# Two mixtures of experts inside a fused GNN kernel: slots by scattered copies, or by tables of rows

## The chip, the cores and the metric

One core of a Trainium2 chip runs the whole program. The metric is the device time of one execution in microseconds; lower is better. The kernel before took 1054.46 us, the median of three runs (1050.37 to 1054.78).

## The reference, cut to what matters

The program is a chain of eight layers on 625 rows of 256 numbers, each `x = x + layer(layernorm(x))`. Four are graph layers, four are feed-forward layers. Two of the latter, the second and the sixth, are mixtures of experts with two experts for each row:

```python
gate = x @ Wg + bg                       # 8 experts in the first mixture, 16 in the second
vals, idx = top_k(gate, 2)
h = gelu(x @ W1[e] + b1[e])              # 256 -> 512; relu in the second mixture
y = h @ W2[e] + b2[e]                    # 512 -> 256
out = sum over the two chosen e of weight * y    # weight 1, or a softmax of vals in the second
```

Only the chosen experts have to be computed. The second mixture ends in a layer norm with gamma and beta. Counted with the reference on its inputs, the 1250 choices fall on the experts of the first mixture as 14, 114, 104, 186, 53, 211, 248 and 320, and on those of the second as 55, 107, 93, 125, 92, 1, 6, 178, 95, 18, 21, 91, 335, 10, 23 and 0.

## The kernel before, in words

The rows lie as five tiles of 125 partitions (`NT` = 5, `P` = 125). A mixture sorts its 1250 choices into blocks of 128 slots (`BS`), each block with one expert, and a loop runs over bodies of three blocks (`UB`). The steps of a mixture, in the function `experts` of each engine:

1. Routing. TensorE makes the gate scores (L849), VectorE finds the two best of each row (L1582 to L1591), makes one-hots of them, ten instructions (L1606), and their sum `chosen` (L1608). TensorE counts with ones and triangular matrices, how many earlier rows chose each expert (L1005, L1004, L1007). VectorE turns counts into blocks (`blocks`, at least one for each expert, L1615), into the expert of each block and the number of bodies (`bexi`), and into a slot for each choice (`slot`, L1652), and then sets the semaphore `routed`. In the first mixture TensorE has 30 transposes of the graph matrices (`transposed_counts`, L958 and L965) between the gate scores and the counting; ScalarE copies them out.
2. Dispatch. GpSimd scatters the rows of XN into a DRAM tensor of slots (`moe_slots`), ten indirect DMAs of 125 rows (L545). Beside it TensorE and VectorE add the weighted second bias: `GW` transposed, multiplied with `B2` (L1024), added to the residual (L1666).
3. The loop. SyncE loads for each of the three blocks 512 KB of W1, 128 KB of slots and 512 KB of W2 (L458, L465, L471), each as soon as its buffer is free. TensorE transposes the block (L1033), VectorE copies it out as `XBT` (L1679), TensorE makes the hidden values (L1044), ScalarE applies the activation (L711), TensorE makes the outputs (L1055), VectorE copies them into `YB` (L1685) and ScalarE stores `YB` into the slots, at the end of its part of the body (L716).
4. Collection. When the last store has landed, GpSimd gathers each row's two results, ten indirect DMAs (L555). VectorE adds them tile by tile (L1698), between the statistics of the next layer norm.

The order on every engine is the order in which the code is written; semaphores are the only thing between engines. The empty slots have to be zero: earlier in the program, while 160 indirect gathers for the first graph layer run on GpSimd (L576), SyncE issues 54 stores of a zero tile into both slot tensors (`zero_block`, L427) between its weight loads.

Of the kernel before, what the change touches and what calls it, by code (L numbers as in the profile page):

```python
# [5 lines left out]
F32 = mybir.dt.float32  # L6
BF16 = mybir.dt.bfloat16
F16 = mybir.dt.float16
# [6 lines left out]
N = 625  # L15
D = 256
# [17 lines left out]
MAXB = 27  # L34
NODES = 255
# [31 lines left out]
def build(nc, a, out, stop=99):  # L67
    v, pe, act, pool, sp = nc.vector, nc.tensor, nc.scalar, nc.gpsimd, nc.sync
    tables = [nc.dram_tensor(f"relation_table{layer}", (R * N, D), F32).ap() for layer in range(2)]

    slots = {tag: nc.dram_tensor(tag + "slots", (MAXB * BS, D), F32).ap() for tag in ("moe0_", "moe2_")}

# [3 lines left out]
    with ExitStack() as ctx:  # L76
# [86 lines left out]
        slot = sb("slot", [P, 2, NT], I32)  # L163
        bexi = sb("bexi", [1, MAXB + 2], I32)
        zrow = sb("zrow", [128, D])
# [56 lines left out]
        bodies = view(13800, [1, MAXB // UB])  # L222

# [117 lines left out]
        def mixture_bodies(eng, second):  # L341

            n = eng.value_load(bexi[0:1, MAXB:MAXB + 1], min_val=1, max_val=MAXB // UB)
            before = eng.value_load(bexi[0:1, MAXB + 1:MAXB + 2], min_val=1, max_val=MAXB // UB) if second else 0
            return n, before

        def block_expert(eng, i, b, second):
            return eng.value_load(bexi[0:1, bass.ds(i * UB + b, 1)], min_val=0, max_val=(E2 if second else E0) - 1)

# [24 lines left out]
        def _(_sp):  # L374
# [50 lines left out]
            def zero_block(tag, b):  # L425

                sp.dma_start(slots[tag].rearrange("(b p) d -> b p d", p=BS)[b], zrow[:]).then_inc(sem("slots_zeroed"), 16)  # L427

            if stop > 0:

                sp.wait_ge(sem("bd_zeroed"), 1)
                for layer in range(2):
                    weights = (later, reused)[layer]
                    for c in range(CH):
# [3 lines left out]
                        if c % 2 == 0 and c // 2 < MAXB:  # L438
                            zero_block(("moe0_", "moe2_")[layer], c // 2)
# [4 lines left out]
            def experts(tag, second, w1, w2, b2):  # L444
                w2v = a[w2].rearrange("e (m p) n -> e p m n", p=128)
                w1v = a[w1].rearrange("e (p k) h -> e p k h", k=KD)
                xv = slots[tag].rearrange("(b p) d -> b p d", p=BS)

                sp.wait_ge(sem("routed"), second + 1)
                sp.dma_start(B2[0:(E2 if second else E0), :], a[b2]).then_inc(sem("b2_in"), 16)  # L450
                n, before = mixture_bodies(sp, second)
                with sp.Fori(0, n) as i:
# [8 lines left out]
                    def load_tokens(b):  # L461

                        sp.wait_ge(sem(f"xb_free{b}"), i + before + 1)
                        sp.wait_ge(sem("dispatched"), 16 * 2 * NT * (second + 1))
                        sp.dma_start(XB[:, b].rearrange("p (e d) -> p e d", e=1),  # L465
                                     xv[bass.ds(i * UB + b, 1)].rearrange("e p d -> p e d")).then_inc(sem(f"x_block_in{b}"), 16)

# [8 lines left out]
                    load_tokens(0)  # L476
# [1542 lines left out]
```

## Time and profile before

| | us |
|---|---|
| median of three runs | 1054.46 |
| the profiled execution | 1051.87 |
| its span | 1050.1 |
| first mixture, gate scores to first expert matmul | 357.0 to 396.4 |
| first mixture, five bodies | 396.4 to 459.7 |
| its collection, to the next layer's first product | 459.7 to 485.0 |
| second mixture, gate scores to first expert matmul | 647.7 to 687.5 |
| second mixture, seven bodies | 687.5 to 772.8 |
| its collection and two layer norms | 772.8 to 808.9 |

TensorE is busy for 80% of the span, VectorE for 45%, ScalarE for 24%, GpSimd for 25%. The chain of waits, the list of what released what from the end backwards, goes through TensorE for 58% of the span and through GpSimd for 11%. In the stretches before and behind the bodies of a mixture TensorE is mostly idle; those are the stretches in which shares over the whole span say nothing, so they are read by the chain and by windows. "Landing" is the time from an issue to the arrival of its last byte. "issue" in a chain is time in which an engine waited for nothing that the profile shows.

### The profile page before, as it was taken

What the parts mean: (1) busy time and instruction counts of PE and PEld (TensorE: products, weight loads), DVE (VectorE), ACT (ScalarE), POOL (GpSimd) and SP (SyncE); (2) the same over time, 40 slices, a digit from 0 to 9 for tenths busy, and PEclk for the clock granted to TensorE, in tenths of its full rate; (3) what the DMA queues carried; (4) which work ended last, traced back from release to release, by engine and by line L of the source; (5) the groups of instructions that cost most, each with busy time, mean ns of one, the idle gap of its engine ahead of it and who ended that gap; (6) DMA issues with size and microseconds to landing.
All of it is one profiled execution on the core that took longest, in us unless ns stands there. A gap on an engine that the chain in (4) does not pass through costs nothing.

```text
span 1050.1 us, 17816 instructions
## 1 busy us (share of the span) xinstructions
PE 837.4 (80%) x4353; PEld 694.5 (66%) x4353; DVE 475.8 (45%) x1381; ACT 247.5 (24%) x715; POOL 264.9 (25%) x255
## 2 busy tenths in 40 slices
PE   4959999889999829946997686289943869899997
PEld 3748887767896718845874465178832656688886
DVE  5028653256555541125658435312226452255554
ACT  2315321279871203320012121023221111000000
POOL 2048877158887040031000000400030002000000
PEclk9969999999999858986998888589975969899999
DMA  6966656356543039930000000389930000599995
GB/s 185 221 171 170 159 133 155 99 139 177 128 112 86 8 90 311 310 114 24 1 1 1 0 1 1 113 292 320 326 105 19 1 0 24 176 295 303 307 314 176
DMA packets 121048, 146.15 MB, mean 139 GB/s; under 512 B 38330, under 2 KB 87161, under 8 KB 121005
## 3 DMA queue, kind: packets, MB, share of 16 engines
q1 hardware_dynamic: 66299, 82.34, 25.0%
q0 software_dynamic: 27104, 27.77, 11.3%
q10 hardware_dynamic: 27602, 35.54, 10.6%
q8 instruction: 18, 0.29, 0.1%
q14 instruction: 25, 0.20, 0.1%
HBM read 119.49 MB, written 25.88 MB: 138 GB/s over the span
## 4 chain that ended last, share of the span: by engine, by line
PE 58%; POOL 11%; DVE 10%; issue 7%; DMA 6%; ACT 3%; DVEq 3%; ACTq 1%; SPq 0%; POOLq 0%; PEldq 0%
PE PS L849 22%; POOL arena L576 7%; PE PS L1055 6%; PE PS L1044 6%; PE PS L895 5%; PE PS L905 4%; PE PS L1073 4%; POOL arena L555 2%; POOL moe_slots L545 2%; DMA relation_table<-arena 1%; DMA arena<-in_L_ffn_w2s 1%; PE PS L1272 1%; DVE bst L1368 1%; DMA moe_slots<-XN,slot 1%; PE PS L1151 1%
## 5 line engine op out<-in xcount | busy, mean ns | idle before, releaser
L576 POOL DMA_INDIRECT arena<-relation_table,GI x160 | 195.8, 1224 | 136.9 <-issue 136.9
L849 PE MATMUL PS<-arena,XT 128*125 128x256 f32 x768 | 172.7, 387 | 9.7 <-DMA arena<-in_L_ffn_w2s 5.0
L849 PEld LDWEIGHTS PS<-arena,XT 128*125 128x125 f32 x768 | 146.6, 192 | 35.3 <-issue 12.3
L895 PE MATMUL PS<-arena 125*125 125x313 bf16 x720 | 127.7, 305 | 8.9 <-ACT arena L671 6.1
L1533 DVE TENSOR_SCALAR arena<-io,EF 125x625 bf16<-125x625 f16 x180 | 78.2, 435 | 73.6 <-PE PS L905 31.3
L895 PEld LDWEIGHTS PS<-arena 125*125 125x125 bf16 x720 | 90.2, 138 | 29.9 <-ACT arena L671 12.6
L1984 DVE SCALAR_TENSOR_TENSOR arena<-PS,arena 125x256 f32<-125x256 f32 x152 | 73.7, 485 | 69.7 <-PE PS L849 64.8
L905 PE MATMUL PS<-arena 125*125 x360 | 100.3, 394 | 3.1 <-DVE arena L1539 1.9
L671 ACT ACTIVATE arena<-arena,WP 125x125 bf16<-125x125 f32 x270 | 84.8, 391 | 16.3 <-DVE arena L1535 14.9
L545 POOL DMA_INDIRECT moe_slots<-XN,slot x20 | 23.8, 1192 | 226.5 <-DVEq L1653 221.0
L1044 PE MATMUL PS<-arena 128*128 128x128 f32 x576 | 75.0, 286 | 5.2 <-DVE arena L1679 5.2
L1044 PEld LDWEIGHTS PS<-arena 128*128 128x128 f32 x576 | 71.7, 200 | 8.4 <-issue 7.7
L849 PE MATMUL PS<-later_w,XT 128*125 128x256 f32 (+2 forms) x280 | 71.5, 413 | 5.0 <-ACT XT L645 4.0
L905 PEld LDWEIGHTS PS<-arena 125*125 125x125 f32 x360 | 58.7, 187 | 19.6 <-issue 15.3
L555 POOL DMA_INDIRECT arena<-moe_slots,slot x20 | 24.3, 1215 | 174.8 <-issue 174.8
L1055 PE MATMUL PS<-arena 128*128 128x256 f32 x288 | 66.5, 381 | 0.5 <-ACT arena L711 0.3
L849 PEld LDWEIGHTS PS<-later_w,XT 128*125 128x125 f32 x280 | 54.4, 198 | 16.8 <-issue 7.2
L711 ACT ACTIVATE arena<-PS,b1T 128x128 f32<-128x128 f32 x144 | 40.7, 372 | 105.3 <-PE PS L1044 72.8
L836 PE MATMUL PS<-ident,XN 125*128 125x125 f32 x56 | 12.8, 342 | 61.5 <-DVE XN L1360 60.2
L1073 PE MATMUL PS<-arena,graph 125*125 125x256 f32 x250 | 56.0, 381 | 3.9 <-DVE arena L1884 2.1
L1055 PEld LDWEIGHTS PS<-arena 128*128 128x128 f32 x288 | 52.9, 190 | 7.5 <-ACT arena L711 1.3
L615 ACT ACTIVATE std<-mv,eps 125x1 f32<-125x1 f32 x45 | 13.2, 294 | 188.9 <-DVE mv L1370 188.9
(381 smaller groups left out, 958.4 us busy)
## 6 DMA issues: line engine op xcount, KB each, us to landing
arena<-in_L_ffn_w SPq DMA_DIRECT2D x42, 512.0 KB, 6.1
arena<-in_L_ffn_w2s SPq DMA_DIRECT2D x76, 256.0 KB, 4.1
arena<-in_L_ffn_w2s ACTq DMA_DIRECT2D x76, 256.0 KB, 4.0
arena<-in_L_ffn_W SPq DMA_DIRECT2D x30, 512.0 KB, 5.4
relation_table<-arena ACTq DMA_DIRECT2D x40, 240.0 KB
moe_slots<-zrow SPq DMA_DIRECT2D x54, 128.0 KB
arena<-moe_slots SPq DMA_DIRECT2D x36, 128.0 KB, 4.2
moe_slots<-arena ACTq DMA_DIRECT2D x36, 128.0 KB, 5.5
```

What stands on the lines that cost most here:

```text
L545: pool.indirect_dma_start(out=slots[tag], out_offset=bass.IndirectOffsetOnAxis(ap=slot[:, k, t:t + 1], axis=0), in_=XN[:, t, :], in_offset ...
L555: pool.indirect_dma_start(out=YG[:, k, t, :], out_offset=None, in_=slots[tag], in_offset=bass.IndirectOffsetOnAxis(ap=slot[:, k, t:t + 1], ...
L576: pool.indirect_dma_start(out=MSG[:, c, :], out_offset=None, in_=tables[layer], in_offset=bass.IndirectOffsetOnAxis(ap=GI[:, c:c + 1], axi ...
L671: last = act.activation(OHB[:, b, i, 0:P], OHF[:, b, :], ACT.Copy, scale=WP3[:, i, bass.ds(c + b, 1)])
L849: last = pe.matmul(dst, XT[:, k, rows(t)], w[:, k, :] if n is None else w[:, k, n], start=start and k == 0, stop=stop_ and k == KD - 1, sk ...
L895: last = pe.matmul(PS[0:P, bank, 0:c1 - c0], OHB[:, b, i, 0:P], OHS[:, b, c0:c1], start=False, stop=False, skip_group_check=True)
L905: return pe.matmul(acc, OHF[:, b, :], MSG[:, bass.ds(c, 1), :], start=False, stop=False, skip_group_check=True)
L1044: last = pe.matmul(hidden_slot(b, m), W1[:, b, k, m * 128:m * 128 + 128], XBT[:, b, k, :], start=(k == 0), stop=(k == KD - 1), skip_group_ ...
L1055: last = pe.matmul(PS[:, 5 + b, 0:D], HT[:, b, m, :], W2[:, b, m, :], start=(m == 0), stop=(m == MH - 1))
L1073: last = pe.matmul(dst, mat[:, j, rows(i)], rhs(j), start=(j == 0), stop=stop_ and j == NT - 1, skip_group_check=True)
L1533: v.tensor_scalar(OHS[:, b, 0:N], io16[:], EF[:, 0, col], None, ALU.is_equal)
L1984: v.scalar_tensor_tensor(out=own, in0=PS[0:P, u, 0:D], scalar=CL[:, t, bass.ds(i * TU + u, 1)], in1=own, op0=ALU.mult, op1=ALU.add).then_i ...
```

## The change

The slot tensor and its zero stores go. In its place stand a table `token_of` (for each slot of a block, which row it holds), a table `target_of` (where its result goes), a DRAM copy of XN (`token_rows`) and a DRAM tensor of results by choice (`expert_rows`).

- SyncE stores XN into `token_rows` as its tiles are normalised, ten DMAs, and loads B2 before it waits for `routed`.
- VectorE makes the one-hots in one instruction, sets `routed` before the slots are known, then makes one-hots of each choice's block and of its place in the block; TensorE multiplies them, ten matmuls of 60 columns, into both tables.
- GpSimd gathers the first three blocks by columns of `token_of`. In the loop it gathers the next body's three blocks and scatters the three results straight to `expert_rows`. The column of a block is copied by VectorE into `staged` first. In the first mixture three more gathers into YB set the counts of `y_stored`.
- SyncE waits for the gather of the third block (`x_block_in2`) before it loads W1 of the third block and W2 of the second and third.
- The results are read back by plain DMAs, from SyncE (tiles 0, 2, 4) and ScalarE (1, 3).
- The transposes of the graph matrices move behind the counting; ScalarE copies `GWT`; the second bias and the rest of the degree arithmetic move behind the loop.
- An expert that nobody chose gets no block. The number of bodies is read with a lower limit of 4.

```diff
-                        if c % 2 == 0 and c // 2 < MAXB:
-                            zero_block(("moe0_", "moe2_")[layer], c // 2)
...
+                for t in range(NT):
+                    sp.wait_ge(sem("xn_ready"), NT * fi + t + 1)
+                    for p0, p1 in ((0, SPLIT), (SPLIT, P)):
+                        sp.dma_start(rows[p0:p1, t], XN[p0:p1, t, :]).then_inc(sem("rows_stored"), 16)
...
                     load_w1(0)
                     load_w1(1)
-                    load_tokens(0)
-                    load_tokens(1)
                     load_w2(0)
-                    load_tokens(2)
+                    sp.wait_ge(sem("x_block_in2"), (i + before) * 16 + 16)
                     load_w1(2)
                     load_w2(1)
                     load_w2(2)
+                collect_rows(sp, tag, n + before, (0, 2, 4))
...
+                with pool.Fori(0, n - 1) as i:
+                    for b in range(UB):
+                        pool.wait_ge(sem("index_staged"), (i + before) * UB + b + 1)
+                        pool.sem_inc(sem("seen"), 1)
+                        gather(staged[:, 0, b:b + 1], b)
+                    for b in range(UB):
+                        pool.wait_ge(sem(f"y_out{b}"), i + before + 2)
+                        pool.sem_inc(sem("seen"), 1)
+                        scatter(b)
...
-                    for b in range(UB):
-                        act.wait_ge(sem(f"y_out{b}"), i + before + 2)
-                        act.dma_start(yv[bass.ds(i * UB + b, 1)].rearrange("e p d -> p e d"),
-                                      YB[:, b].rearrange("p (e d) -> p e d", e=1)).then_inc(sem(f"y_stored{b}"), 16)
+                collect_rows(act, tag, n + before, (1, 3))
...
-                v.tensor_scalar(blocks[:, 0, 0:ne], blocksi[:, 0:ne], 1.0, None, ALU.max)
+                v.tensor_copy(blocks[:, 0, 0:ne], blocksi[:, 0:ne])
...
+                for i in range(2 * NT):
+                    v.tensor_scalar(in_row[:, i, :], io16[:, 0:BS], slot_mod[:, i:i + 1], None, ALU.is_equal).then_inc(sem("slot_one_hots"), 1)
+                v.wait_ge(sem("table_mm"), second + 1)
+                v.tensor_copy(token_of, PS[:, 5, 0:TABLE])
+                v.drain().then_inc(sem("block_tables"), 1)
...
                 def tokens(i, b):
                     v.wait_ge(sem(f"xb_free{b}"), i + before + 2)
+                    v.tensor_copy(staged[:, 0, b:b + 1], token_of[:, bass.ds(i * UB + (UB + b), 1)]).then_inc(sem("index_staged"), 1)
                     v.tensor_copy(XBT[:, b], PS[:, b % 2, 0:2 * BS].rearrange("p (k n) -> p k n", k=KD)).then_inc(sem("xbt"), 1)
 
                 def outputs(i, b):
 
+                    v.wait_ge(sem(f"y_stored{b}"), (i + before) * 16 + 16)
+                    v.tensor_copy(staged[:, 1, b:b + 1], target_of[:, bass.ds(i * UB + b, 1)])
                     v.wait_ge(sem(f"w2_free{b}"), i + before + 2)
-                    v.wait_ge(sem(f"y_stored{b}"), (i + before) * 16 + 16)
                     v.tensor_copy(YB[:, b, :], PS[:, 5 + b, 0:D]).then_inc(sem(f"y_out{b}"), 1)
```

How the instructions stand now, at the places that the prediction speaks of. On GpSimd, around the first mixture, before:

```order
L545 DMA moe_slots<-XN,slot 3456x256 x10
L343 TENSOR_LOAD bexi
L343 ISA x2
L551 ISA
L555 DMA arena<-moe_slots,slot 125x256 x10
```

and in the changed kernel, where `arena` in the first rows is XB, then YB (L576), and in the last row YB:

```order
L558 DMA arena<-moe_token_rows,arena 128x256 x3
L576 DMA arena<-moe_token_rows,arena 128x256 x3
L579 UNCONDITIONAL_BRANCH
L579 ISA
L558 DMA arena<-moe_token_rows,arena 128x256
L582 REGISTER_ALU
L558 DMA arena<-moe_token_rows,arena 128x256
L582 REGISTER_ALU
L558 DMA arena<-moe_token_rows,arena 128x256
L587 REGISTER_ALU
L563 DMA moe_expert_rows<-arena 5090x256 x3
```

Ten indirect DMAs stood ahead of the loop and ten behind it; now three (six in the first mixture) stand ahead of it, six in each body, and the last three scatters behind it.

On TensorE, from the gate scores of the first mixture into its counting, before:

```order
L849 MATMUL PS<-wg,XT 125x8 x10
L958 MATMUL PS<-ident,graph 64x125 x5
L965 MATMUL PS<-ident,graph 125x125 x25
L1005 MATMUL PS<-chosen,upper_b 125x8
L1004 MATMUL PS<-chosen,ones_b 125x8
L1005 MATMUL PS<-chosen,upper_b 125x8
L1004 MATMUL PS<-chosen,ones_b 125x8 x2
```

and in the changed kernel, from the end of the counting to the last instruction ahead of the loop's set-up:

```order
L1039 MATMUL PS<-chosen,upper_b 125x8
L1038 MATMUL PS<-chosen,ones_b 125x8 x4
L1039 MATMUL PS<-chosen,upper_b 125x8
L1041 MATMUL PS<-chosen,ones_b 125x8 x5
L1046 MATMUL PS<-ident,arena 8x125 x5
L995 MATMUL PS<-ident,graph 64x125 x5
L1002 MATMUL PS<-ident,graph 125x125 x25
L1053 MATMUL PS<-arena 128x60 x10
```

The counting no longer stands behind the transposes of the graph matrices; the ten table products do.

On VectorE, from the slots' sums to the end of the routing, before:

```order
L1639 TENSOR_TENSOR place<-PS,blocks 125x5x8
L1642 CAST bexi<-arena 1x27
L1644 CAST bexi<-arena 1x1
L1645 TENSOR_TENSOR place<-place,one_hot 125x5x8
L1647 TENSOR_TENSOR place<-place,one_hot 125x5x8
L1650 TENSOR_REDUCE slotf<-place 125x5 x2
L1652 CAST slot<-slotf 125x10
```

and in the changed kernel, from the first instruction behind `routed` to the last one-hot:

```order
L1697 TENSOR_TENSOR place<-arena,one_hot 125x10x8
L1699 TENSOR_REDUCE slotf<-place 125x10
L1701 CAST slot<-slotf 125x10
L1703 TENSOR_SCALAR arena<-slot 125x10
L1705 CAST arena<-arena 125x10
L1707 SCALAR_TENSOR_TENSOR arena<-arena,slotf 125x10
L1708 TENSOR_TENSOR arena<-ioleaf,arena 125x300
L1711 TENSOR_TENSOR arena<-rows_of,arena 125x10
L1712 TENSOR_TENSOR arena<-arena,rows_of 125x10x30
L1714 TENSOR_TENSOR arena<-arena 125x10x30
L1717 TENSOR_SCALAR arena<-io,arena 125x128 x10
```

The slots are no longer the end of the routing; the instructions from L1703 on stand between them and the first block's transfer.

## Rows read from the trace of the kernel before

**Rows 1.** Windows: us, busy per engine, PE clock, DMA share, GB/s

```profile
357.00:395.10 38.10, 17.60 (x85) 14.88 (x85) 15.36 (x79) 4.56 (x13) 11.92 (x10) 0.54 0.23 68
395.10:459.70 64.60, 61.52 (x390) 55.93 (x390) 12.22 (x30) 23.09 (x65) 0.00 (x0) 0.96 0.87 283
646.00:686.00 40.00, 11.45 (x59) 8.71 (x59) 13.97 (x79) 2.42 (x4) 11.92 (x10) 0.55 0.27 81
686.00:772.80 86.80, 83.05 (x546) 76.61 (x546) 17.13 (x43) 24.01 (x84) 0.00 (x0) 0.97 0.91 301
```

**Rows 2.** Chain, first mixture: start us, length us, what

```profile
357.00 4.34 PE PS L849 x20
...
369.73 0.17 DVE blocksi L1611
...
374.61 0.92 issue
...
389.01 3.82 DMA moe_slots<-XN,slot
393.04 2.05 DMA arena<-moe_slots
...
396.44 3.77 PE PS L1044 x16
...
446.84 0.44 DVE arena L1685
...
459.25 0.44 DVE arena L1685
```

**Rows 3.** Chain, second mixture, same columns

```profile
647.65 2.34 PE PS L849 x20
...
651.78 0.16 DVE gidf L1591
...
654.61 0.25 DVE chosen L1608
...
657.24 0.17 DVE blocksi L1611
...
661.01 0.17 DVE arena L1638
...
677.57 6.33 DMA moe_slots<-XN,slot
...
687.52 3.65 PE PS L1044 x16
...
748.73 0.43 DVE arena L1679
...
760.75 0.43 DVE arena L1679
```

**Rows 4.** The page, costliest groups and DMA issues: count, busy and mean ns; KB, us

```profile
L576 POOL DMA_INDIRECT arena<-relation_table,GI x160 | 195.8, 1224 | 136.9 <-issue 136.9
...
arena<-moe_slots SPq DMA_DIRECT2D x36, 128.0 KB, 4.2
```

**Rows 5.** Timeline, end of the first mixture: start us, us, engine, line

```profile
468.30 1.05 DVE L1698 SCALAR_TENSOR_TENSOR X<-arena,gwt,X 125x256 f32<-125x256 f32 x2 [8.63 <-DMA arena<-moe_slots,slot]
...
480.35 1.04 DVE L1698 SCALAR_TENSOR_TENSOR X<-arena,gwt,X 125x256 f32<-125x256 f32 x2 [0.59 <-DMA arena<-moe_slots,slot]
...
482.70 0.41 DVE L1360 TENSOR_SCALAR XN<-X,mv,rstd 125x256 f32<-125x256 f32 x1
```

**Rows 6.** Line L545, first mixture only

```profile
DMA to landing us min/median/max: 3.6/3.8/5.6
```

**Rows 7.** Line L545, second mixture only

```profile
DMA to landing us min/median/max: 3.8/4.3/6.3
```

**Rows 8.** Line L458, both mixtures

```profile
DMA to landing us min/median/max: 3.6/4.6/7.3
```

**Rows 9.** Timeline, VectorE in the first gather stage

```profile
84.10 0.24 DVE L1536 TENSOR_SCALAR arena<-io,EF 125x125 bf16<-125x125 f16 x1
```

More of the change, by code:

```diff
@@ L550, in experts, with gather @@
-                for b in range(UB):
-                    pool.wait_ge(sem(f"y_stored{b}"), (n + before) * 16 + 16)
-                pool.sem_inc(sem("seen"), 1)
-                for t in range(NT):
-                    for k in range(2):
-                        pool.indirect_dma_start(
-                            out=YG[:, k, t, :], out_offset=None, in_=slots[tag],
-                            in_offset=bass.IndirectOffsetOnAxis(ap=slot[:, k, t:t + 1], axis=0)).then_inc(sem(f"collected{t}"), 16)
+                def gather(rows, b):
+                    pool.indirect_dma_start(
+                        out=XB[:, b, :], out_offset=None, in_=token_rows[tag],
+                        in_offset=bass.IndirectOffsetOnAxis(ap=rows, axis=0)).then_inc(sem(f"x_block_in{b}"), 16)
@@ L559, in _ @@
+                for b in range(UB):
+                    pool.wait_ge(sem(f"y_out{b}"), n + before + 1)
+                    pool.sem_inc(sem("seen"), 1)
+                    scatter(b)
             if stop > 0:
@@ L996, in experts @@
                 last.then_inc(sem("route_mm"), 1)
-                if not second:
-                    transposed_counts()
                 pe.wait_ge(sem("chosen"), second + 1)
@@ L1008, in experts @@
                 last.then_inc(sem("route_mm"), 1)
+                pe.wait_ge(sem("bias_operands"), 2 * second + 1)
+                for t in range(NT):
+                    last = pe.transpose(PS[0:ne, 7 if t < NT - 1 else 4, rows(t % 4)], GW[:, t, 0:ne], ident[0:P, 0:P])
+                last.then_inc(sem("bias_mm"), 1)
+                if not second:
+                    transposed_counts()
+                for i in range(2 * NT):
+                    pe.wait_ge(sem("slot_one_hots"), 2 * NT * second + i + 1)
+                    last = pe.matmul(PS[:, 5, 0:2 * TABLE], in_row[:, i, :], block_rows[:, i].rearrange("p j b -> p (j b)"),
+                                     start=(i == 0), stop=(i == 2 * NT - 1), skip_group_check=True)
+                last.then_inc(sem("table_mm"), 1)
+                pe.wait_ge(sem("bias_operands"), 2 * second + 2)
                 pe.wait_ge(sem("routed"), second + 1)
@@ L1068, in experts @@
                     outputs(i, 2)
+                pe.wait_ge(sem("b2_in"), 16 * (second + 1))
+                for t in range(NT):
+                    pe.matmul(PS[0:P, t, 0:D], GWT[0:ne, rows(t)], B2[0:ne, :], start=True, stop=True).then_inc(sem("bias_mm"), 1)
             def spmm(mat, rhs, i, dst, stop_=True):
@@ L1693, in experts @@
                     outputs(i, 2)
+                if not second:
+                    degree_scales()
+                for t in range(NT):
+                    v.wait_ge(sem("bias_mm"), (NT + 1) * second + 2 + t)
+                    v.tensor_tensor(total[:, t, :], PS[0:P, t, 0:D], base[:, t, :], ALU.add)
+                v.drain()
             def collect(t, second, acc):
```

164 lines of the change are left out of this document (96 added, 68 removed).

## The prediction

> **What bounds the kernel now.** I read the windows by stage first, then the chain of waits inside the two mixtures, then the landing times of the transfers. The windows show two kinds of stretch [rows 1]. In the bodies of both mixtures TensorE is busy for 61.5 of 64.6 and 83.1 of 86.8 us, at a granted clock of 0.96 and 0.97, with a DMA share of 0.87 and 0.91: TensorE is the bound and the transfers stand close behind it. In the heads (38.1 and 40.0 us) TensorE is busy for 17.6 and 11.5 us and the clock is 0.54 and 0.55, that is, the lower of its two levels.
>
> The chain says what the heads wait for. In the first mixture the gate products end at 361.3 (357.00 + 4.34), the counting is read by VectorE only at 369.73, the slots are there at 374.6, then come GpSimd's ten scatters up to the last at 389.01, 3.82 until it lands, 2.05 for the first block load, and the first expert matmul starts at 396.44 [rows 2]. In the second the gate products end at 650.0 (647.65 + 2.34), the counting is read at 657.24, the last scatter lands 6.33 after 677.57, and the expert matmuls start at 687.52 [rows 3]. Behind the bodies the last copy into YB ends at 459.7, the first collected tile is added at 468.30 and the last at 480.35 [rows 2, 5]. A body lasts 12.41 in the first mixture (446.84 to 459.25) and 12.02 in the second (748.73 to 760.75) [rows 2, 3]. There are 36 block loads, so 12 bodies, three blocks each [rows 4]. Everything below is priced on these pieces.
>
> **One body fewer.** Rounding the choices of the reference's inputs up to blocks of 128 gives 13 blocks in the first mixture either way, so 5 bodies. In the second it gives 18, and the old "at least one block for each expert" makes it 19, since one expert of the 16 is chosen by nobody. 19 blocks are 7 bodies, 18 are 6. 5 and 7 are the 12 of the trace. So one body goes: -12.0 [rows 3]. The count with the smallest distance to a multiple of 128 is 125, so rounding in the gate can't bring a block back easily.
>
> **The head of the second mixture.** The ten one-hots between `gidf` (651.78) and `chosen` (654.61) and the softmax ahead of them become one instruction and one sum: 2.83 becomes about 0.6 (two small operations with a drain, 0.17 to 0.25 each, and a start), so -2.2 [rows 3]. The counting is read at 655.0 instead of 657.24. `routed` comes after the cast at 661.01 and one sum, 4.2 behind the counting, so at 659.3. Behind it stand eight steps with a drain. Between 657.24 and 661.01 lie nine such steps in 3.77, two of them of 432 elements, so 0.42 a step as a top and 0.17, the shortest duration, as a floor; with 0.36 the eight cost 2.9 (1.4 to 3.4). Ten one-hots of 128 elements: one of 125 elements takes 0.24 alone [rows 9] and less behind another; I take 1.6 (up to 2.4). The last table product, the copy and its drain: 0.7. Sum 5.2, so the tables stand at 664.5. GpSimd starts 0.92 after a semaphore [rows 2] and needs 1.51 for one indirect DMA (1.21 to 1.22 and 0.3 between them; ten took 13.5 from the first start to the last). The second gather starts at 666.9. The rows show no gather in this stretch, but scatters of the same size beside the same W1 loads and parameter loads: 3.8 to 6.3, median 4.3 [rows 7]; I take 5.0. TensorE needs the first two blocks before its first hidden product, the second lands at 671.9, and transposes take 0.6: 672.5 instead of 687.52, -15.0 (-12.5 to -16.5). W1 is issued some 5 us behind `routed`, at about 665, and lands 3.6 to 7.3 later [rows 8], in time at the median and level with the blocks at the worst.
>
> **The head of the first mixture.** Here the transposes of the graph matrices leave the path: the counting is read 8.4 behind the gate products, against 7.25 in the second mixture, where none stand in between [rows 2, 3]. Now 7.25, less the 2.2 for the one-hots and about 0.3 for fewer experts, is 4.7, so 366.0 instead of 369.73. The transposes of about 7 us now stand ahead of the table products: 366.0, 0.9 for the transposed weights, 7.0, and the ten products (0.7 to 1.5), about 375; VectorE's chain alone would give 366.0 + 3.5 + 5.2 = 374.7. I take 375.3 for the tables. The second gather starts 2.43 later, lands 5.0 later (3.6 to 5.6 for scatters beside the first W1 loads [rows 6]) and the first expert matmul starts at 383.3 instead of 396.44: -13.1 (-11 to -15). VectorE's degree sums of some 4.5 us, which stood beside the scatters, fit before the first block. W1 is freed by TensorE behind the table products, at 375, and lands by 380 (382.3 at the worst).
>
> **The held-back transfers.** SyncE's wait for the third gather has behind it W1 of block three and W2 of blocks two and three, and all loads of the next body. In the first body the third gather lands 1.5 after the second; W1 of block three issued then lands 4.6 later (3.6 to 7.3 [rows 8]), about 5.5 after the first hidden product starts, and is needed about 7.5 after it. At the worst that is a stall of 0.7 in each mixture. In later bodies GpSimd does the last scatter of the body before, three gathers and two scatters: with a cycle of 6 x 1.51 = 9.1 it has 3 to spare in 12. The third gather starts some 5 after the first hidden product, lands by 11, and W1 of block three is needed at 19.5. I take 0. If this cover is gone, a body gets as long as its DMA work with a gap: share 0.91 of 12.0 is 10.9 [rows 1], and 3 us of idle queue make 14, +2.
>
> **In the bodies.** VectorE copies a column of one element for each partition ahead of `XBT`, which is what TensorE waits for: 0.07 (a step without drain) to 0.42, I take 0.15, times 11: +1.7. ScalarE no longer waits for YB and issues three stores at the body's end, which is where the first mixture loses 0.39 against the second (12.41 against 12.02); 0.2 to 0.4 over 5 bodies: -1.2. Together +0.5.
>
> **A rule against the change.** GpSimd's indirect DMAs move out of stretches where VectorE is idle or adds, into bodies where it copies. The trace has 160 of them beside VectorE's one-hots at 1.224 us each [rows 4]; ten to the mixture, in a quiet stretch, took 1.2. By that, nothing. The Trainium skill, "SBUF — State Buffer", in the section "Who interferes with whom", says that a VectorE copy in a two-port mode locks GpSimd out of a shared port for the whole instruction, so that it can't write descriptors. By it a body's six DMAs would wait for at most VectorE's busy time. By the rows that is 17.1 us in seven bodies [rows 1], 2.4 a body: 9.1 + 2.4 = 11.5, still below 12.0, so the sum stays as it is.
>
> **The tails.** From the end of YB (459.7) to the first added tile it was 8.6 [rows 2, 5]: store, wake, gather. Now it is wake 0.92, a scatter of 3.8 to 4.3 [rows 6, 7], and a plain load, 2.05 for 128 KB [rows 2], a bit more for 250 KB, with an issue: 7.6. The bias sums and degree scales (five operations of a tile at about 0.41 [rows 5] and 1.0, behind five products) end before that. Then the tiles came every 3.01, GpSimd's two gathers; now they come by VectorE's own pace, from 480.35 to the end of the norm at 483.1 [rows 5], 2.76 at most, and the first has no norm ahead. The last tile starts at about 7.6 + 10.0 instead of 20.7: -3.0 (-1 to -5), twice: -6.0.
>
> **The zero stores.** 54 issues of 128 KB go from SyncE, where between them it only waits for gathers. The gathers run at GpSimd's own pace; 0.02 of their mean 1.224 would be 3 us over 160. I take 0 (0 to -3).
>
> **Sum.** -12.0 - 15.0 - 13.1 + 0.5 - 6.0 = -45.6. The profiled execution took 1051.87 (span 1050.1): 1006.3. The median of the runs is 2.6 above it, the lowest 1.5 below; I forecast 1006.
>
> **Rivals.**
> - *The held transfers stall.* For it: 0.91 of the DMA time is used in the bodies. Against: about 8 us between landing and need in later bodies. +2 in each of 11 bodies: 1028. If only the first bodies stall, it is 1 or 2, inside the forecast.
> - *The seventh body stays* (a choice falls to the empty expert, or the count is not what I make it): +12.2, 1018.
> - *Lean heads.* The gathers land in 4.0 and a head's 0.7 of copy is shorter, the tails give 4.5 each, the zero stores give 3: 1006 - 2 - 3 - 3, and 1 or 2 for the higher clock after a shorter idle stretch: 997.
> - *GpSimd becomes the bound in the bodies*, the slower side. Six indirect DMAs a body, each with a wait and a small increment. It decides from (12.0 + 45.6/11)/6 = 2.7 us a DMA with its gap, against 1.51. At 3.3 a body lasts 19.8: +7.8 x 11 = 86, 1092. Against it: GpSimd's gathers of the first layers hold 1.224 behind waits of their own [rows 4]. For it: a woken GpSimd needs 0.92, and if each of the six paid that, it would be 6 x 2.13 = 12.8 a body, +0.8 x 11 = 9, 1015.
> - *The change doesn't do what it says*: the gathers are bound to routing just as the scatters were. Then only the missing body and the tails count: 1034.
>
> **How the numbers follow.** Forecast 0.62 (1000 to 1013 by itself); lean heads 0.11; seventh body or woken DMAs 0.12; stalls 0.09; heads that give little 0.03; GpSimd bound 0.03. Range 994 to 1020 leaves out about 0.17. About 0.5% is what a measurement of this kernel tells from no change; all but the last case are far outside it. Faster 0.96, same 0.01, slower 0.03.
>
> **What would show it.** The profile after has 33 block gathers for the loop, 528 hidden and 264 output matmul rows instead of 576 and 288, 12.1 to 12.3 between equal instructions of two bodies, GpSimd with six indirect DMAs in each body at 1.2 and idle time between them, 25 to 26 us from the gate products' start to the first expert matmul in both mixtures, and under 18 from the last YB copy to the last collected tile. The prediction is wrong if bodies exceed 13, if TensorE waits for W1 of block three, or if VectorE's step from `routed` to the tables takes over 8.

## The result: 1016.8 us, 37 us faster, and the profile after

The changed kernel took 1016.78 us (median of 4, 1015.08 to 1019.87) against 1053.24 for the kernel before (1050.37 to 1054.78) beside it: ratio 0.966, 95% interval 0.9627 to 0.9693. The forecast was 1006 with a range of 994 to 1020: inside the range, 10.8 too low. The profiled execution took 1016.42, its span 1014.5.

The windows by stage, as [rows 1] of before; the columns are the same:

```profile
359.30:385.20 25.90, 14.33 (x89) 11.96 (x89) 14.40 (x72) 5.38 (x15) 5.71 (x6) 0.65 0.30 93
385.20:447.50 62.30, 59.49 (x389) 54.98 (x390) 13.57 (x60) 22.97 (x65) 25.25 (x26) 0.98 0.87 282
447.50:468.30 20.80, 5.25 (x19) 2.86 (x18) 12.79 (x41) 3.69 (x8) 0.98 (x2) 0.54 0.29 75
632.00:658.20 26.20, 9.28 (x60) 7.21 (x60) 12.74 (x73) 2.10 (x4) 2.90 (x3) 0.53 0.29 95
658.20:737.20 79.00, 71.08 (x468) 65.29 (x468) 16.50 (x70) 20.52 (x72) 31.09 (x32) 0.98 0.87 274
737.20:769.00 31.80, 5.17 (x19) 2.79 (x18) 23.35 (x67) 5.17 (x13) 0.97 (x1) 0.53 0.20 49
```

The bodies look as they did (clock 0.98, DMA share 0.87), and now GpSimd is at work in them. The heads shrank; the second keeps the lower clock (0.53), the first has 0.65, a mean of both levels. The page's groups show the count of work:

```profile
L612 POOL DMA_INDIRECT arena<-relation_table,GI x160 | 196.5, 1228 | 138.2 <-issue 138.2
...
L558 POOL DMA_INDIRECT arena<-moe_token_rows,arena x33 | 31.7, 960 | 253.2 <-DVEq L1720 235.3
...
L1081 PE MATMUL PS<-arena 128*128 128x128 f32 x528 | 67.9, 284 | 8.4 <-DVE arena L1736 6.7
```

528 hidden matmuls are 11 bodies, where [rows 4] had 12 (36 block loads). Cut at the same places, the two profiled spans give:

| stretch | before | after | difference | forecast |
|---|---|---|---|---|
| start to the first gate products | 357.0 | 359.3 | +2.3 | 0 |
| first head, to the first expert matmul | 39.4 | 25.9 | -13.5 | -13.1 |
| first mixture, end of its head to the next layer's product | 88.5 | 83.1 | -5.4 | -3.0, bodies about 0 |
| middle | 162.7 | 163.7 | +1.0 | 0 |
| second head | 39.9 | 26.2 | -13.7 | -15.0 |
| second mixture's bodies, to the last YB | 85.3 | 79.0 | -6.3 | -12.0, bodies +0.5 |
| its tail | 36.1 | 31.9 | -4.2 | -3.0 |
| tree stage, to the last output scatter's issue | 235.1 | 234.4 | -0.7 | 0 |
| from there to the end of the span | 6.1 | 11.1 | +5.0 | 0 |
| sum | 1050.1 | 1014.5 | -35.6 | -45.6 |

Two rows carry the miss: the second mixture's bodies lack 5.2 of the 11.5 forecast for them, and the end grew by 5.0. The chain of waits of the second mixture, from the tables to the second body (start us, length us, what; `arena<-moe_token_rows` is the gather of a block, answering to the scatter in [rows 3]):

```profile
648.05 1.71 PE PS L1053 x10
...
649.78 0.19 DVE arena L1719
...
650.05 0.76 issue
650.81 0.73 POOL arena L558
...
652.10 0.97 POOL arena L558
...
653.38 5.79 DMA arena<-moe_token_rows,arena
...
659.32 0.34 SPq L481
...
659.75 0.38 SPq L487
...
660.23 13.21 DMA arena<-in_L_ffn_w
...
673.56 2.00 PE PS L1092 x8
...
676.15 0.12 DVE arena L1735
676.28 0.37 DVE arena L1736
...
676.77 2.05 PE PS L1081 x16
```

The head went as drawn: table products, copy, a wake of 0.76, gathers. Then the third gather lands, 5.79 behind its issue, and only there does SyncE issue W1 of block three (L481) and W2 of blocks two and three (L487). The last of these lands 13.21 later, and TensorE waits for it at 673.56. The first body lasts 18.58 (658.19 to 676.77) where the steady ones last 12.22 and the first body of the kernel before took 13.66. TensorE waits for all three of the held loads, first for W1 of block three, then for W2 of block two and of block three (timeline: start us, us, engine, line, in brackets the idle time ahead and what ended it):

```profile
666.96 2.05 PE L1081 MATMUL PS<-arena 128*128 128x128 f32 x16 [1.73 <-DMA arena<-in_L_ffn_w]
...
670.61 1.99 PE L1092 MATMUL PS<-arena 128*128 128x256 f32 x8 [1.60 <-DMA arena<-in_L_ffn_w]
...
673.56 1.99 PE L1092 MATMUL PS<-arena 128*128 128x256 f32 x8 [0.96 <-DMA arena<-in_L_ffn_w]
```

That is 4.3 us of waiting. The windows show the queues in this stretch, first up to the release, then behind it:

```profile
653.50:659.30 5.80, 2.37 (x9) 1.74 (x10) 0.97 (x4) 0.00 (x0) 1.61 (x2) 0.50 0.39 130
659.30:676.80 17.50, 12.45 (x76) 10.78 (x75) 2.59 (x12) 3.42 (x12) 4.02 (x5) 0.96 0.94 287
```

They carried 130 GB/s for six microseconds (23 GB/s in the last 3.3 of them), and then stood at a share of 0.94. In the first mixture the same wait led to no stall: its first body took 13.57 and the next ones 12.35 (13.1 to 14.7 in the profiles of the variants, 14.1 in the kernel before).

The end is in no chain. It shows on the line of GpSimd's last instruction, which drains the engine when the last output has landed. The lines are of the kernel before and of the changed one (count, ns, start):

```profile
L76 POOLq DRAIN  x1: 1862/1862/1862, 1048.0 to 1048.0; - x1
```

```profile
L77 POOLq DRAIN  x1: 6935/6935/6935, 1007.3 to 1007.3; - x1
```

The columns are minimum, median and maximum in ns. 1.86 became 6.94 us.

### The profile page after: what moved, and what is told of

The parts are those of the page before. It is cut to its first block, busy times and chain, and to the rows that moved or that the text cites. A ratio compares the mean times of both kernels' runs of the same rounds, so it can differ in the third digit from the quotient of the medians.

```text
span 1014.5 us, 17619 instructions
## 1 busy us (share of the span) xinstructions
PE 824.7 (81%) x4295; PEld 681.4 (67%) x4295; DVE 479.4 (47%) x1441; ACT 246.2 (24%) x707; POOL 284.5 (28%) x285
## 3 DMA queue, kind: packets, MB, share of 16 engines
q0 software_dynamic: 25296, 31.65, 12.2%
## 4 chain that ended last, share of the span: by engine, by line
PE 57%; DVE 11%; DMA 9%; POOL 8%; issue 6%; DVEq 3%; ACT 3%; ACTq 0%; SPq 0%; POOLq 0%; PEldq 0%
PE PS L886 22%; POOL arena L612 8%; PE PS L1081 6%; PE PS L932 5%; PE PS L1092 5%; PE PS L942 5%; PE PS L1114 4%; DMA relation_table<-arena 2%; DMA arena<-in_L_ffn_w2s 1%; DVE bst L1409 1%; DMA arena<-in_L_ffn_w 1%; DMA arena<-moe_token_rows,arena 1%; PE PS L1313 1%; DVE XN L1401 1%; PE PS L1192 1%
## 5 line engine op out<-in xcount | busy, mean ns | idle before, releaser
L612 POOL DMA_INDIRECT arena<-relation_table,GI x160 | 196.5, 1228 | 138.2 <-issue 138.2
L558 POOL DMA_INDIRECT arena<-moe_token_rows,arena x33 | 31.7, 960 | 253.2 <-DVEq L1720 235.3
L1081 PE MATMUL PS<-arena 128*128 128x128 f32 x528 | 67.9, 284 | 8.4 <-DVE arena L1736 6.7
L1081 PEld LDWEIGHTS PS<-arena 128*128 128x128 f32 x528 | 64.8, 198 | 11.6 <-issue 11.1
L1092 PE MATMUL PS<-arena 128*128 128x256 f32 x264 | 61.5, 382 | 2.6 <-DMA arena<-in_L_ffn_w 2.6
L1584 DVE TENSOR_SCALAR arena<-io,EF 125x125 f32<-125x125 f16 x102 | 31.4, 322 | 56.5 <-PE PS L942 50.8
L753 ACT ACTIVATE arena<-PS,b1T 128x128 f32<-128x128 f32 x132 | 37.1, 372 | 83.4 <-PE PS L1081 51.5
L1114 PEld LDWEIGHTS PS<-arena,graph 125*125 125x125 f32 x250 | 46.5, 188 | 12.7 <-DVE arena L1949 2.5
L651 ACT ACTIVATE std<-mv,eps 125x1 f32<-125x1 f32 x45 | 13.2, 294 | 171.0 <-DVE mv L1411 171.0
L1092 PEld LDWEIGHTS PS<-arena 128*128 128x128 f32 x264 | 48.4, 190 | 9.1 <-ACT arena L753 1.8
```

The source lines that it names most:

```text
L558: pool.indirect_dma_start(out=XB[:, b, :], out_offset=None, in_=token_rows[tag], in_offset=bass.IndirectOffsetOnAxis(ap=rows, axis=0)).the ...
L612: pool.indirect_dma_start(out=MSG[:, c, :], out_offset=None, in_=tables[layer], in_offset=bass.IndirectOffsetOnAxis(ap=GI[:, c:c + 1], axi ...
L753: act.activation(HT[:, b, m, :], hidden_slot(b, m), func, bias=b1T[:, bass.ds(e * MH + (b1off + m), 1)]).then_inc(sem("hidden"), 1)
L1081: last = pe.matmul(hidden_slot(b, m), W1[:, b, k, m * 128:m * 128 + 128], XBT[:, b, k, :], start=(k == 0), stop=(k == KD - 1), skip_group_ ...
L1092: last = pe.matmul(PS[:, 5 + b, 0:D], HT[:, b, m, :], W2[:, b, m, :], start=(m == 0), stop=(m == MH - 1))
L1114: last = pe.matmul(dst, mat[:, j, rows(i)], rhs(j), start=(j == 0), stop=stop_ and j == NT - 1, skip_group_check=True)
```

## The experiments

Kernels run together share their runs of the kernel before, and each ratio is to those. Set one holds the control, the kernel without the wait, the late parameters and the extra block; set two the parameters on SyncE, the part alone, the early drain and the forty gathers; set three the rest. No set but the first has the changed kernel itself in it, and its ratio was 0.966 once and 0.968 once; so a variant of the other sets is compared with it through the ratios, and a difference of some 0.005 (5 us) is not shown by them alone. The bodies of a mixture are taken here to the end of the last output matmul, and the tail from there to the next layer's product (32.4 in the changed kernel's second mixture).

**The changed kernel again**, as control.

> The changed kernel once more, unaltered, as the control of this set: about 1016.8 us, ratio to the kernel before 0.966. Its profile answers one open question: in the profiled execution of the changed kernel 11.1 us lay between the issue of the last output scatter (1003.40) and the end of the span (1014.5), against 6.1 us in the kernel before (1043.98 to 1050.1). If that is a property of the kernel, this profile shows 11 us again; if it is chance of one execution, it shows 6 to 7 us and a span of about 1010.

1020.37 us (1016.69 to 1022.01), ratio 0.9682 (0.9654 to 0.9709), span 1014.6. The last drain took 6.935 us to the nanosecond again, and the end 11.0. The 5 us are a property of the kernel. The second mixture's first body was long again, 18.8.

**The wait on the third gather taken out.**

```diff
-                    sp.wait_ge(sem("x_block_in2"), (i + before) * 16 + 16)
```

> The changed kernel without the wait on x_block_in2, so that SyncE issues W1 of block 3 and W2 of blocks 2 and 3 in each body as soon as their buffers are free. Theory 1, the held transfers leave the DMA queues near empty from 653.5 to 659.3 and then late by that much: the first body of the second mixture goes from 18.6 back to 13.7 us, and the time falls by about 4.9, to 1012. In the first mixture, whose first body showed no stall, nothing. Rival, the weights in the queue delay the gathers of the first body: they land 1 to 3 us later, the first expert matmul of each mixture with them, and the gain is 4.9 minus 2 to 6: 1011 to 1018. If the hold-back pays in the later bodies (their gathers land sooner with it), their period grows from 12.35 and 12.22 without it, and the time is above 1017.

1017.62 us, ratio 0.9658 (0.9632 to 0.9684): not to be told from the control's. The profile shows two effects that cancel. The second mixture's first body fell from 18.6 to 14.8, but from the first gather's start to the first expert matmul it took 8.94 instead of 7.3 to 7.4 (the six kernels that have the wait and the parameter loads), and in the first mixture 9.48 where the kernels with the wait have 7.3 to 8.5. The later periods, 12.35 and 12.22, did not move. So the hold-back speeds the gathers of each mixture's start and does nothing afterwards. The chain of waits of this kernel also shows what keeps company with it:

```profile
653.53 13.97 ACTq L727
...
670.03 0.38 ACT arena L752
...
670.45 0.70 PE PS L1091 x2
```

ScalarE's issue of one parameter load (L727, the broadcast of `b1s`) was held for 13.97 us, and the first hidden activation (L752) came only behind it. That made the parameter loads a suspect of their own.

**The parameter loads moved behind ScalarE's collects.**

```diff
                 if not second:
                     degrees()
-                else:
-                    tree_constants()
...
                 collect_rows(act, tag, n + before, (1, 3))
+                if second:
+                    tree_constants()
```

> The changed kernel with ScalarE's loads of the tree stage's parameters (issued 645.61 to 660, beside the first gathers of the second mixture) moved behind the second mixture's bodies. Theory 1 (the hold-back alone starves the first body): nothing in the first body, 1017, or 1 to 3 us more if the parameters are then late for the tree stage. Rival (the parameter loads share the queues with the gathers and the held weights, and they are why the second mixture stalls and the first does not): the gathers' third landing falls from 5.8 to about 4 us, the first body falls from 18.6 to 14 to 15 us, and the time is 1012 to 1014.

1022.01 us, ratio 0.9687 (0.9662 to 0.9711), no better than the control, and yet the rival was right about the place: the first body took 14.27 with the wait still in place, and gather to first expert matmul 5.90. What was won went in the tail, 39.95 instead of 32.4. Its chain:

```profile
738.69 0.61 ACTq L724
...
739.69 5.33 ACTq L726
...
745.45 5.59 ACTq L728
...
751.07 1.28 ACT L651
```

ScalarE sits in its own issues, 5.33 and 5.59, with the square root of the layer norm (L651, its table load first) behind them. During the second of these the DMA engines were nearly idle: a share of 0.15 and 45 GB/s from 745.5 to 751.

**The same loads on SyncE, behind its collects.**

```diff
                 collect_rows(sp, tag, n + before, (0, 2, 4))
+                if second:
+                    sp.dma_start(w1r[:, 0, :], ...)      # and the other four
```

> The changed kernel with the five loads of the tree stage's parameters taken from ScalarE (ahead of the second mixture's bodies) and given to SyncE behind its collects of that mixture, where its queue is idle from about 755 until the tree's weights at 863. With ScalarE's loads moved behind its own collects the second head was 1.2 us shorter and the bodies 4.2 shorter, but the tail 7.6 longer. Theory (the 7.6 were ScalarE's own: the issue of the broadcast load holds the engine that normalises; the stall of the first body came from the parameters and the held weights together): head -1.2, bodies -4.2, tail 0, so about 5.4 less than the changed kernel, 1011 to 1013. Rival (the 7.6 came from the parameters' traffic beside the collects, whoever issues it): the tail is again 5 to 8 longer and the time 1017 to 1021.

1013.44 us, ratio 0.9605 (0.9576 to 0.9634). Head 24.65, first body 14.26, tail 32.6: the first theory in all three places. The 7.6 of the tail were the issuing engine's, not the traffic's: SyncE was held for 5.05 and 5.57 by the same two issues in the same stretch, and nothing waited behind it.

This kernel also shows how the three held loads land when they are released together without the parameter loads beside them. W1 of block three is the first pair of lines, the two W2 are the second (count, issue in ns, start; then landing in us):

```profile
L481 SPq DMA_DIRECT2D arena<-in_L_ffn_w x1: 340/340/340, 660.0 to 660.0; - x1
DMA to landing us min/median/max: 3.4/3.4/3.4
...
L487 SPq DMA_DIRECT2D arena<-in_L_ffn_w x2: 383/419/455, 660.4 to 660.9; - x2
DMA to landing us min/median/max: 4.5/5.5/6.6
```

In the changed kernel W1 landed 7.4 after its issue and the last W2 13.2. Counted from the first expert matmul, W1 was there after 3.1 us here and after 8.6 there; 1.5 of that is the earlier release (0.3 ahead of the matmul against 1.1 behind it), the rest the landing.

**At least one block for each expert.**

```diff
-                v.tensor_copy(blocks[:, 0, 0:ne], blocksi[:, 0:ne])
+                v.tensor_scalar(blocks[:, 0, 0:ne], blocksi[:, 0:ne], 1.0, None, ALU.max)
```

> The changed kernel with at least one block for every expert again, so that the second mixture runs its seventh body. Theory: one body more at 12.2 us, 1029, with the second mixture's L1081 at 616 instructions instead of 528. The rival, that the seventh body's weights were also what crowded the queue elsewhere, would make it more than 13.

1030.52 us, ratio 0.9781 (0.9741 to 0.982) against the control's 0.9682: 10.4 us by the ratios, 10.9 to 11.9 by the profile, where the bodies of the second mixture take 90.4 in place of 78.5 to 79.5 and 12.22 lie between one body and the next. The hidden matmuls number 576, 12 bodies of 48; the 616 of the expectation was a miscount, here and in the next run, which has 528. Its last drain took 7.262.

**The same part alone, on the kernel before** (the two lines above exchanged).

> The kernel before with one part of the change alone: experts without tokens get no block, so that the second mixture runs six bodies and not seven. Prediction: 12.0 us less (one body), ratio 0.9886 +-0.001, with 528 instructions on its first expert matmul line in place of 616. The rival, that the seventh body was hidden in part behind the reads of the slots, gives less than 10. GpSimd's last drain stays at 1.86.

1040.34 us, ratio 0.9875 (0.9854 to 0.9895); the bodies of the second mixture fell from 84.9 to 72.9 and no other stretch moved by over 0.5. 13.2 us by the ratio, 12.0 by the profile; a body costs about the same in either kernel, and little beside its own length. The drain stayed at 1.862.

**A drain of GpSimd in its idle time.**

```diff
+                pool.drain()
                 for t in range(NT):
                     pool.wait_ge(sem("x_final"), t + 1)
```

> The changed kernel with one drain of GpSimd added ahead of the loop of output scatters, where GpSimd then waits some 50 us anyway. At the kernel's very end GpSimd's own drain took 6.94 us in every profile of the changed kernel against 1.86 in the kernel before, which is the whole of the 5.0 us that the end grew. Theory A, the drain works off something that the earlier indirect DMAs of GpSimd left behind, once: the early drain takes about 5 us in idle time, the last one falls to about 2, and the time by 5, to about 1013. Theory B, the last drain's length goes by the program as a whole (how many DMAs it issued): the early drain changes nothing, 6.9 again and 1017 to 1020.

1010.94 us (1010.67 to 1011.63), ratio 0.9593 (0.9574 to 0.9612). The early and the last drain:

```profile
L632 POOLq DRAIN  x1: 9102/9102/9102, 857.6 to 857.6; - x1
```

```profile
L77 POOLq DRAIN  x1: 464/464/464, 1008.9 to 1008.9; - x1
```

Theory A: 9.1 us at 857.6, where GpSimd had nothing else to do, and 0.464 at the end, so that the end takes 4.6 instead of 11.1, less even than the 6.1 of before.

**Forty gathers of 128 rows in the kernel before.**

```diff
                 for t in range(NT):
+                    for k in range(8):
+                        if k % 4 == 0 and t + k:
+                            pool.wait_ge(sem("spare_in"), 16 * (8 * t + k))
+                        pool.indirect_dma_start(out=spare[:, k % 4, :], in_=tables[0], ...)   # row 0, 128 times
                     pool.wait_ge(sem("x_final"), t + 1)
```

> The kernel before with 40 extra indirect gathers of 128 rows on GpSimd (eight ahead of each of the five output scatters, where it waits over 20 us each time), whose rows nobody reads. It asks what lengthens GpSimd's last drain: 1.86 us in the kernel before (210 indirect DMAs, all of 125 rows), 6.94 in the changed one (239, of which 69 of 128 rows), 7.26 with the seventh body back (245, of which 75). If it is the number of indirect DMAs (0.175 each from the first pair), the drain here takes 8.9 us; if it is those of 128 rows (0.072 to 0.074 each from both pairs), 4.7 to 4.8; if it is neither but the change's order of scatters and gathers, 1.86 as before. The time otherwise stays that of the kernel before, 1053 to 1056, plus the drain's growth.

```profile
L76 POOLq DRAIN  x1: 5134/5134/5134, 1082.5 to 1082.5; - x1
```

The drain took 5.134, 3.27 more than before: 0.082 for each of the forty, near the 0.073 of the theory (4.7 to 4.8) and far from the count of all indirect DMAs (8.9). The time was a miss: 1086.93 us, ratio 1.0315 (1.0283 to 1.0347). The gathers weren't hidden: GpSimd waited 4.4 to 9.4 us for every four of them to land, the output scatters stood behind them, and the time grew by 33. Why they land so late beside the tree's weights (one row read 128 times, or full queues) was not separated.

**The zero stores back**, 54 of 128 KB into a tensor that nobody reads.

```diff
+                        if c % 2 == 0 and c // 2 < MAXB:
+                            sp.dma_start(zero_rows[...][c // 2], zrow[:]).then_inc(sem("slots_zeroed"), 16)
```

> The changed kernel with the zero stores of the kernel before put back into a tensor that nobody reads: 54 stores of 128 KB on SyncE, one for every other chunk of the two gather stages. The prediction took their removal at nothing. Theory: the time stays with the changed kernel's (1017 to 1020), the first gate products with the 358.9 to 362.0 us that the profiles of the changed kernel and its variants show. Rival 1, the stores' traffic had cost something in the gather stages: 2 to 6 us more. Rival 2, their removal cost the 2 us by which the first gate products are late (359.3 against 357.0): they go back to about 357.

1017.32 us (1013.7 to 1018.0), ratio 0.9632 (0.9613 to 0.9652), first gate products at 359.1: neither a cost nor a gain shows that is clear of the difference between the sets. The 2.3 us at the start stay unexplained; among the profiles of the changed kernel and its variants this mark lies between 357.8 and 362.0, so much of it may be chance of one execution.

**The index copy behind `XBT`.**

```diff
-                    v.tensor_copy(staged[:, 0, b:b + 1], token_of[...]).then_inc(sem("index_staged"), 1)
                     v.tensor_copy(XBT[:, b], ...).then_inc(sem("xbt"), 1)
+                    v.tensor_copy(staged[:, 0, b:b + 1], token_of[...]).then_inc(sem("index_staged"), 1)
```

> The changed kernel with VectorE's copy of the next index column put behind its copy of the transposed token block instead of ahead of it. The period of the bodies in the second mixture was 12.22 us against 12.02 before, with the small copy (0.12 to 0.13 us and the gap behind it) on the path from the transposes to the expert matmuls. Theory: the period returns to about 12.05 in the second mixture and from 12.35 to about 12.2 in the first, in all 1.5 to 2 us less. Rival (the copy is not what lengthens the body; what comes behind it, the copy of the results, is then late by the same): the periods stay and so does the time.

1015.4 us, ratio 0.9638 (0.9621 to 0.9655). The timeline of TensorE in the first mixture (start us, us, engine, line, in brackets the idle time ahead and its releaser), two bodies of this kernel and then two of the changed one:

```profile
397.69 2.05 PE L1081 MATMUL PS<-arena 128*128 128x128 f32 x16 [0.53 <-DVE arena L1735]
...
409.85 2.05 PE L1081 MATMUL PS<-arena 128*128 128x128 f32 x16 [0.51 <-DVE arena L1735]
```

```profile
398.79 2.05 PE L1081 MATMUL PS<-arena 128*128 128x128 f32 x16 [0.72 <-DVE arena L1736]
...
411.14 2.05 PE L1081 MATMUL PS<-arena 128*128 128x128 f32 x16 [0.69 <-DVE arena L1736]
```

The period is 12.16 instead of 12.35 and in the second mixture 12.03 instead of 12.22: 0.19 in every body, 9 periods, 1.7 us. The ratio alone, against the control's of another set, would not prove it.

**The three edits together** (parameters on SyncE, early drain, index copy behind).

> Three edits on the changed kernel together: the tree stage's parameters on SyncE behind its collects (alone: head of the second mixture -1.5, its bodies -4.3, tail the same), the early drain of GpSimd (alone: end 4.6 in place of 11.1 us), and the staged copy behind the token block's. If they add up: -5.5, -6.4 and 0 to -2 from the changed kernel's 1017 to 1020, so 1003 to 1007, ratio to the kernel before about 0.954. If the gains share a cause, less than the larger two.

1005.14 us (999.4 to 1007.65), ratio 0.9523 (0.9501 to 0.9546), span 1002.0: they add up. Second head 24.0, its bodies 73.5, end 4.6, periods 12.16 and 12.03. This beats both kernels, the changed one by 12 us in the medians and 14 to 17 by the ratios.

**The same without the wait on the third gather.**

> The same three edits, and the wait on x_block_in2 taken out. Theory: the hold-back itself is worth what the two heads lost without it (2.1 and 1.8 us), and its price was the stall of the second mixture's first body, which needed the parameter loads beside it; with those gone the wait is all gain, so this kernel is 3 to 4 us slower than the same with the wait. Rival, the wait starves the queue in either case: this one is equal or faster.

1009.74 us, ratio 0.9565 (0.9543 to 0.9587); the intervals just meet at their ends. Gather to first expert matmul is 9.67 and 8.73 against 7.63 and 5.31, and the second mixture's first body takes 14.36 in both. The wait is worth some 4 to 5 us (4.4 by the ratios, 5.5 by these two stretches) once the parameter loads are gone; beside them it was worth nothing.

## Why the prediction was right in its mechanism and 11 us low

*One body fewer*: right. Priced at 12.0; 12.1 in the kernel before, and a seventh body is absent from the trace.

*The heads*: right, the first with some luck. -13.5 and -13.7 against -13.1 and -15.0. From `gidf` to `chosen` it was 0.56 and 0.73 against the 0.6 of the working. In the first head the tables stood 16.9 behind the start of the gate products, 1.4 earlier than the working had them (18.3), and from there to the first expert matmul it took 9.1 in place of 8.0, with a gather that landed 6.69 after its start where 5.0 was taken: two misses that cancel in the main. In the second they add up to the 1.3 that are lacking: the tables stood 1.1 later (18.0 against 16.9; the gate products alone took 2.98 in place of 2.34), and the rest took 8.2 in place of 8.0, with the third gather landing 5.79 after its issue. Without the parameter loads 4.4 was the longest landing in that head.

*The held-back transfers*: the step that failed. "In the first body ... W1 of block three issued then lands 4.6 later ... At the worst that is a stall of 0.7 in each mixture. ... I take 0." In the first mixture it held. In the second the landing time of 4.6 came from [rows 8], with the queues as they were in the kernel before, and the step asked only for W1 of block three. The release came where the step had it (1.1 behind the first hidden product, against 0.9), but W1 landed after 7.4, and the two W2, which the step had not priced at all, after up to 13.21; 2.56 of TensorE's 4.3 us of waiting were for these. The term was +4.9 instead of 0 to 0.7. What the step left out is the parameter loads, which ScalarE was issuing from 645.61 to 659.94: without them the same three loads, released together just the same, landed after 3.4, 4.5 and 6.6, and no stall came. How five loads of 634 KB in all slow the others so much was not found. The rival named this stall, priced only in the later bodies (+2 each, which did not come) and at 1 or 2 in the first ones. It takes both: without the wait the first body takes 14.8, without the parameter loads 14.3, with both 18.3 to 18.8 in six kernels.

*In the bodies*: the sizes were right and the sign too. The small copy was taken at 0.15 a body and costs 0.19. ScalarE's stores gone from the first mixture's body gave back 0.25 (12.41 to 12.35, with 0.19 paid).

The trace shows no such lengthening: beside VectorE's copies these DMAs took 0.94 to 1.01, and 0.94 to 0.99 in the quiet head. It is no test of the rule either, since the large copies of the bodies (L1736 and L1743) read `PS`, and no run shows whether they are in the two-port mode that the rule speaks of.

*The tails*: -4.5 and -4.2 instead of -3.0 each, near the 4.5 that the lean case had. The collected tiles follow each other at 2.29 by VectorE's pace, against the bound of 2.76:

```profile
446.54 0.97 POOL moe_expert_rows L563
...
448.27 2.42 DMA moe_expert_rows<-arena
...
450.76 0.41 SPq L373
...
451.23 4.08 DMA arena<-moe_expert_rows
...
455.33 0.49 DVE X L1763
...
457.64 0.48 DVE X L1763
...
459.94 0.48 DVE X L1763
...
462.23 0.48 DVE X L1763
```

*The zero stores*: right at nothing, by the experiment.

*The signs that the prediction named*: 528 and 264 matmul rows, 12.22 to 12.35 between bodies, 25.9 and 26.2 us of head, and 16.6 from the last YB to the start of the last collected tile (17.6 to its end) all came; the DMAs of 1.2 us did not, and one sign of error did, TensorE's wait for W1 of block three. So by its own signs the prediction was wrong in that step, and its number came inside the range all the same.

*The end*: no step priced it, and nothing in the rows of before tied the last drain to the number or form of the indirect DMAs. It is +5.0, shown by the early drain to be work put off and not work of the last DMA.

So -45.6 + 4.9 (first body) + 0.3 (the second mixture's other bodies) + 5.0 (drain) + 3.3 (start and middle, which also spread between profiles) + 1.3 (second head) - 2.7 (tails) - 2.0 (first mixture's head and bodies, and the tree stage) is -35.5, against the -35.6 measured. The misses of both signs are of several microseconds, so the 10.8 are a remainder and not the size of one error: 14.8 too low and 4.7 too high.

## What to carry to other kernels

When a wait holds back several large transfers, ask when each of them is needed, not only the first, and which other transfers share the queues at the moment of release. Three loads of 512 KB released together landed in 3.4 to 6.6 us with the queues otherwise free and in 7.4 to 13.2 beside the parameter loads; a landing time from steady state was good for the one case and not for the other. Look where an engine's queue holds loads that nobody needs soon: they cost first by their place (beside the gathers and the held weights), and then by the engine that issues them. And compare the last microseconds of two kernels line by line, since work that an engine puts off shows only where it is drained; a drain placed in its idle time took 6 us off the end.

## What the hardware showed that was not expected

- An indirect DMA of 128 rows holds GpSimd for 0.94 to 1.01 us, one of 125 rows for 1.18 to 1.39 (1.21 in the median of 160), with rows of 1 KB in both (mean 960 ns of 33 against 1228 of 160). It is so in one and the same kernel too: the forty of 128 rows in the kernel before took 0.946 in the median.
- GpSimd's final drain grew with the 128-row DMAs: 1.862 us with none of them, 5.134 with 40, 6.935 with 69 (in seven profiles the same to the nanosecond), 7.262 with 75. After a drain of 9.1 us in mid-program it took 0.464. What the engine puts off there was not found.
- The issue of one load can hold its engine for long, and not only while the DMA engines are busy. The broadcast of `b1s` (124.5 KB) held ScalarE for 10.73 us in the changed kernel, among them 3.3 (656 to 659.3) at a DMA share of 0.07, for 13.97 without the wait on the third gather, and for 5.59 in the tail at a share of 0.15; SyncE it held for 5.57 there. What sets this time was not found.
